# Moving the expert-weight transposes: one step at each score tile of the fourth batch, eight behind the last projection

### What does this kernel compute?

```python
def attn(x, Wq, bq, Wk, bk, Wv, bv, Wo, bo, layerscale):
    q, k, v = x @ Wq.T + bq, x @ Wk.T + bk, x @ Wv.T + bv
    scores = layer_norm(q) @ layer_norm(k).T / sqrt(128)      # per batch, 1024 x 1024
    out = sigmoid(scores - log(1024)) @ v
    return (out @ Wo.T + bo) * layerscale

def ffn(x, gate_w, expert_bias, w_up, w_down):                 # w_up (8,512,128), w_down (8,128,512)
    weights = softmax(x @ gate_w.T + expert_bias)
    top_w, top_i = top_k(weights, 2)                           # top_w normalised to sum 1
    out = sum over e of sparse_w[..., e] * (gelu(x @ w_up[e].T) @ w_down[e].T)
    return layer_norm(out) + x

x = x + layernorm(attn(layernorm(x)))
x = x + layernorm(ffn(layernorm(x)))
```

### Which lines change?

Eight steps are put one at each of the tiles J = 24 to 31 (experts 0 to 3, "wu" and "wd" in turn), and the eight steps of experts 4 to 7 behind the three projection steps of the last batch, ahead of the first `expert` step. Before, four steps stood in each batch, at its tiles 0, 1, 5 and 6. The work of each step is as it was. SyncE's program is not edited; its waits on `number[("wd", e - 2, 0)]` follow the steps.

```diff
         def weights_of(J):
 
-            b, j = divmod(J, BT)
-            n = {0: 0, 1: 1, 5: 2, 6: 3}.get(j)
-            return [] if n is None else [("wu" if n % 2 == 0 else "wd", 2 * b + n // 2, 0)]
+            n = J - (NJ - BT)
+            return [] if n < 0 else [("wu" if n % 2 == 0 else "wd", n // 2, 0)]
...
+        NJ = B * BT
         CHOOSE = ("choose_first", "choose_second")
...
-        plan += [("step", NJ, ("rt", B - 2, 0))] + [("step", NJ, ("pj", B - 1, g)) for g in range(3)]
+        plan += [("step", NJ, ("rt", B - 2, 0))]
+        plan += [("step", NJ, ("pj", B - 1, g)) for g in range(3)]
+        plan += [("step", NJ, (kind, e, 0)) for e in range(BT // 2, E) for kind in ("wu", "wd")]
```

### What did one profiled run look like?

The page is one execution under the profiler, slowest core; times in us unless marked ns, Lnnn a source line. Parts: engine busy times, 40 slices in busy tenths (PEclk is TensorE's granted clock), DMA queues, the critical chain, the costliest instruction groups (busy, mean ns, idle before and its releaser), DMA issues.

```text
span 400.5 us, 8010 instructions
## 1 busy us (share of the span) xinstructions
PE 326.8 (82%) x2001; PEld 261.5 (65%) x2001; DVE 267.3 (67%) x1331; ACT 173.0 (43%) x398; POOL 148.9 (37%) x176
## 2 busy tenths in 40 slices
PE   2867999989988999999798888999999899990000
PEld 1525566655654666666797878999999799990000
DVE  5277765268889687877698585443343478993893
ACT  1367164424662275745535145334434333340540
POOL 6000000000006710670077777777775433542030
PEclk9996999999999999999999699999999989997555
DMA  4997101992011301113277266777766796646211
GB/s 125 353 424 305 51 3 34 434 424 80 4 50 34 107 20 53 43 53 125 87 219 217 97 204 185 221 232 229 228 219 226 197 306 231 205 130 201 97 53 52
DMA packets 47803, 65.69 MB, mean 164 GB/s; under 512 B 6312, under 2 KB 33200, under 8 KB 46480
## 3 DMA queue, kind: packets, MB, share of 16 engines
q1 hardware_dynamic: 43216, 55.81, 41.1%
q0 software_dynamic: 4544, 9.38, 7.3%
HBM read 15.95 MB, written 28.77 MB: 112 GB/s over the span
## 4 chain that ended last, share of the span: by engine, by line
PE 39%; DVE 29%; issue 12%; POOL 9%; ACT 7%; DMA 2%; DVEq 0%; POOLq 0%; SPq 0%
PE psO L777 8%; POOL results L529 7%; PE psO L802 7%; PE psS L793 7%; PE psW L728 3%; PE psS L688 2%; PE psS L686 2%; PE psS L687 2%; ACT QK L604 2%; DVE bst L873 2%; DVE QK L982 2%; PE psW L748 2%; ACT probs L657 1%; DVE scrap L1159 1%; DVE proj_gate L1000 1%
## 5 line engine op out<-in xcount | busy, mean ns | idle before, releaser
L521 POOL DMA_INDIRECT sorted_x<-rec,slots x64 | 62.3, 974 | 171.1 <-DVEq L1062 152.5
L529 POOL DMA_INDIRECT results<-yo,rows x78 | 76.1, 975 | 46.9 <-DVE yo L1128 34.1
L802 PE MATMUL psO<-wdn,probs 128*128 x624 | 85.5, 281 | 5.2 <-ACT probs L621 2.8
L621 ACT ACTIVATE probs<-psS 128x512 f32<-128x512 f32 x78 | 46.5, 597 | 92.7 <-PE psS L793 91.4
L793 PE MATMUL psS<-xe,w_tile 128*128 128x128 f32 x624 | 85.1, 281 | 0.3 <-ACT xe L624 0.3
L802 PEld LDWEIGHTS psO<-wdn,probs 128*128 128x128 f32 x624 | 77.4, 195 | 7.8 <-issue 7.3
L793 PEld LDWEIGHTS psS<-xe,w_tile 128*128 128x128 f32 x624 | 78.5, 197 | 0.6 <-issue 0.6
L657 ACT ACTIVATE probs<-psS,neg_log_s,r_k 128x1024 f32<-128x1024 f32 x32 | 38.4, 1201 | 60.1 <-PE psS L688 60.1
L777 PE MATMUL psO<-probs,v_gate 128*128 128x512 f32 x128 | 60.2, 593 | 0.0
L1128 DVE COPY yo<-psO 128x128 f32<-128x128 f32 x78 | 22.6, 290 | 46.3 <-PE psO L802 43.0
L686 PE MATMUL psS<-qT_hi,kT_hi 128*128 128x512 f32 x64 | 37.8, 591 | 0.0
(11 more groups left out here) (205 smaller groups left out, 447.8 us busy)
## 6 DMA issues: line engine op xcount, KB each, us to landing
w_tile<-wup SPq DMA_DIRECT2D x78, 256.0 KB
sorted_x<-yo SPq DMA_DIRECT2D x2, 8450.0 KB, 25.7
xin<-sorted_x SPq DMA_DIRECT2D x78, 65.0 KB
X<-in_L_attn_x_dram SPq DMA_DIRECT2D x4, 512.0 KB, 5.7
stage_up<-in_L_ffn_w_up_dram SPq DMA_DIRECT2D x8, 256.0 KB, 3.0
stage_dn<-in_L_ffn_w_down_dram SPq DMA_DIRECT2D x8, 256.0 KB, 3.3
QK<-results SPq DMA_DIRECT2D x4, 512.0 KB, 4.7
v_gate<-results SPq DMA_DIRECT2D x4, 512.0 KB, 5.9
```

Source lines behind the costliest of these rows:

```text
L521: pool.indirect_dma_start(xs[h][:, :], bass.IndirectOffsetOnAxis(ap=slots[:, h, c, t:t + 1], axis=0), rec[:, h * HT + t, :], None).then_in ...
L529: pool.indirect_dma_start(zs_dram[h][:, :], bass.IndirectOffsetOnAxis(ap=rows[:, h, i:i + 1], axis=0), yo[:, t % OUTS, :], None).then_inc( ...
L621: act.activation(hT[:, t % 2, :], psU[:, t % 2, :], ACT.Gelu).then_inc(hT_ready, 1)
L802: ins = pe.matmul(psY[:, t % 2, :], hT[:, t % 2, c * P:(c + 1) * P], w, start=(c == 0), stop=(c == IC - 1))
```

### How fast was the old version?

| what | value |
|---|---|
| median of 3 runs | 400.3 us |
| profiled execution, its own time | 402.25 us |
| its span in the trace | 400.5 us |
| TensorE (PE) busy | 326.8 us, 82% of the span |
| VectorE (DVE) busy | 267.3 us, 67% |
| ScalarE (ACT) busy | 173.0 us, 43% |
| GpSimd (POOL) busy | 148.9 us, 37% |
| PE busy in 75 to 110, 110 to 145, 160 to 180 us | 32.7 of 35, 31.13 of 35, 20.00 of 20 |
| PE busy in 240 to 300 us (experts) | 58.65 of 60 |
| PEclk (granted TensorE clock in tenths of full) in the slice from 220 us | 6 |
| first scores of tile J = 24, 27, 31 | 158.45, 169.81, 184.69 us |
| second clearing (`sorted_x<-yo`, L395) issued | 68.60 us |

### What was predicted before the run?

TensorE was taken as the limit where the change acts, its sum near zero, so transfers decide: first xin at 209 us, VectorE's first rows_f 12 us later than 196.9, kept to the end; likeliest 412.5 us, range 405 to 418.

### Faster or slower?

Run time went up by 4.8%.

| | before | after |
|---|---|---|
| median, us | 400.82 (400.18 to 401.79, 4 runs) | 420.01 (419.7 to 420.72, 4 runs) |
| span of the profiled execution, us | 400.5 | 419.0 |
| TensorE busy, us | 326.8 | 333.2 |
| last projection begins / first `xin` turned, us | 192.10 / 194.35 | 191.82 / 216.33 |
| first `rows_f`, us | 196.92 | 216.32 |

The ratio is 1.0479 (1.045 to 1.0509): 19.2 us slower. The last rows of the table place it: at the last projection the two kernels are level, at the first expert tile the changed one is 19 to 22 us behind (19.4 at `rows_f`, 22.0 at `xin`), and 18.5 us are still there when the experts end.

The account below looks back on a forecast made before the run.

Parts of the forecast that it names:

- On TensorE alone the move sums to near zero.: Whole move: 6.5 us saved in batches one to three, 2.7 us more in the fourth, 5.3 us behind the last projection.
- The second clearing falls behind the second expert's step, and the load for expert 4 queues behind the clearing.: SyncE's order, fourth batch: clearing asked for after the step ending near 166.5 us, takes 25.7; expert 4's load lands near 194.
- The rival, in which the clearing shares the engines fairly with the later loads: Transfers ahead of the experts: their start moves by less than the 8 us saved, end at 398 us; chance of faster 0.04.
- I count 6.5 us: Batches one to three: up to 8.0 us of steps leave, but VectorE already makes TensorE wait, so 6.5 us saved.
- That may add 1 to 3 us; I count little.: TensorE idle some 14 us in three pieces; a slower clock afterwards may add 1 to 3 us, counted as little.
- 192.5: Fourth batch: the second clearing starts after the step ending near 166.5 us, takes 25.7 us and ends at 192.5 us.
- The chain behind the clearing, 16.5 us to the first tokens (192.5 to 209): Behind the clearing: expert 4's load near 194 us, last pair drained at 202.5, weight copies, first xin landed at 209.
- 4.1 us of issue before the first xin load: Behind the last transposes: four w_tile copies take 4.1 us to issue before the first xin load, which lands 2.4 us on.

### Why the prediction missed: the right chain, entered too early and run at too fast a clock

The forecast was 412.5 us in a range of 405 to 418; the kernel took 420.0 against 400.8. The direction was right. The main cause of the 19.2 us is that the last eight transposes and all that must follow them stand behind the last projection, where TensorE has no other work to put between them: from the start of that projection to the first turned expert tile it takes 24.5 us (191.82 to 216.33), where it took 2.25 us (192.10 to 194.35). With this tail alone, and experts 0 to 3 left in the first two batches, the kernel took 414.2 us, 13.4 more than before, though its last projection began 3.5 us earlier. With all eight experts put into the fourth batch instead, and no tail, it took 406.5, 5.7 more.

- **On TensorE alone the move sums to near zero.** Right as a count of work: a transpose pair holds it 0.44 + 0.89 us wherever it stands at full clock. The last projection began at 191.82 us after and 192.10 before.
- **The second clearing falls behind the second expert's step, and the load for expert 4 queues behind the clearing.** The mechanism was right. The clearing took 25.1 us, to 197.8, and the load asked for at 179.27 us landed at 198.66, 0.8 us later. The Trainium skill, "DMA: Bandwidth & Descriptors", section "Queues, rings and completion order", says that on each DMA engine the descriptors are consumed in ring order; this trace agrees. With the clearing asked for early the kernel took 415.4 us, 4.6 less. The rival, in which the clearing shares the engines fairly with the later loads, did not happen: none of the four loads asked for behind it landed before its end.
- **"I count 6.5 us" saved in the first three batches, and of the clock "That may add 1 to 3 us; I count little."** This is the step that failed. At the fourth batch's first transposes 3.1 us of the saving were left, not 6.5. TensorE itself got 7.5 us ahead, and the routing step there, which waits for VectorE's choice of experts, came 6.2 us earlier, close to the count. But TensorE's wait ahead of it grew from 0.98 to 2.29 us, and it then ran some 6 us at half its clock, 0.43 us for a product that takes 0.23: that took the other 3.1 us. With products that nobody reads put into the waits the same stretch ran at full clock and those transposes began at 154.37 us instead of 157.18. The Trainium skill, "TensorE: Matmul & The Clock Gate", Part 1, names the two levels, 1.2 and 2.4 GHz; the 0.43 and 0.23 us agree with them.
- **The end of the clearing, "192.5".** It was 197.8, 5.3 us later. By that sum the clearing is asked for at 166.8 us (192.5 less 25.7), and it was asked for at 172.71. Of these 5.9 us, 3.1 are the slow clock and 0.3 the rest of the point above. Another 1.8 us are in the tile of the second expert's step, mostly two projection steps that stand ahead of it there (1.3 us and a wait of 0.28 us) and that the sum left out, and 0.7 us are the asking for expert 3's loads. The clearing itself was 0.6 us shorter than the 25.7 of the sum.
- **The chain behind the clearing, 16.5 us to the first tokens (192.5 to 209).** It took 18.4 us (197.8 to 216.2). Again it is the clock: behind the wait of 4.6 us the transposes of experts 4 and 5 took 5.6 us (198.79 to 204.4), twice their 2.7. Behind the wait of 7.2 us the first expert tiles ran at half clock too. Kept busy by such products through three waits, TensorE held a granted clock of 1.00 and the kernel took 416.9 against 399.7 us, a loss of 17.1 and not 19.2. So the slow clock costs 2 to 3 us of the whole, within intervals that overlap a little, and not the 6 that its two stretches come to: part of what a faster clock gives back is waited away at the transfers.
- **Four `w_tile` copies, "4.1 us of issue before the first xin load".** Right: from the last transpose, done at 209.2 us, it took until 216.33 to the first turned tile, with the copies asked for from 210.11 on and the first tokens at 214.22. With the token loads asked for ahead of the weight copies, and the clearing early, the kernel took 410.5 us, 4.9 less than with the clearing early alone; about 1 us of that is a shorter stretch of slow clock before the fourth batch. These requests were hidden under the fourth batch before the change.

So the chain was named, but its start was put 5.3 us too early and its length taken at full clock. With only the third and fourth batch emptied of steps, the routing step came a single microsecond earlier for 2.7 us of work removed: there VectorE's chain, and not TensorE's work, set the time.

The kernel with the clearing early and the tokens first still loses 9.7 us. Its trace places most of that: from the start of the last projection to the first product of an expert tile it takes 15.8 us (190.74 to 206.55), where it was 3.0 (192.10 to 195.08). The eight transposes hold 5.3 us of it, and waits for other engines and for transfers add up to 6.1. Which of these waits could be removed stays open: those for the loads of experts 6 and 7 (1.13 and 0.23 us) are a small part, and more staging buffers were not tried. Why the same wait of 2.3 us is followed by a slow clock in one kernel and not in another stays open too.

### What carries over to other kernels?

When work moves later, do not sum only the engine that does it: walk the in-order queue of the engine that issues its transfers, and ask what else stands in that queue behind a wait on the moved step, here a clearing of 25.1 us, the first weight copies and the first token loads. Work that is hidden between other work costs its own duration, and the same work ahead of a stage that needs all of it costs its latencies as well: eight steps of 5.3 us cost 17 us there. Taking work off a busy engine pays only until the next engine's chain, and the wait that follows can cost again through a slower clock.

### What did the runs show of the hardware?

- A queued transfer can hold the one who asks: with the 8.45 MB clearing in flight, SyncE's request at 187.21 us took 8.24 us, and with the clearing done early the same request took 0.51 us.
- Loads of 256 KB asked for 6.6 to 14.5 us behind that clearing landed only 0.8 to 2.9 us after its end (13.3 to 19.4 us each); with the clearing done early they took 2.9 to 3.8 us.
- The length of a wait did not decide the clock alone. Ahead of the routing step of the fourth batch TensorE waited 0.98 us before the change, and full clock followed. With the change it waited 2.29 us, and some 6 us of half clock followed. With only experts 4 to 7 moved it waited 2.29 us too, and full clock followed.
- Products that nobody reads, put into three waits, held the granted clock at 1.00 (from 0.63 and 0.70).
